# Attention mix as three products of rounded parts, in a decoder layer on one core

**Profile.** The page is one execution under the profiler, slowest core; times in us unless marked ns, Lnnn a source line. Parts: engine busy times, 40 slices in busy tenths (PEclk is TensorE's granted clock), DMA queues, the critical chain, the costliest instruction groups (busy, mean ns, idle before and its releaser), DMA issues. The chain is left out here.

```text
span 858.7 us, 15560 instructions
## 1 busy us (share of the span) xinstructions
PE 828.0 (96%) x5032; PEld 683.5 (80%) x5032; DVE 654.8 (76%) x1284; ACT 521.3 (61%) x1376; POOL 561.1 (65%) x563
## 2 busy tenths in 40 slices
PE   6899999999999999999999999999999998899998
PEld 5888888888888888888888888888887874356666
DVE  7777777778777877787778777867777889888874
ACT  4656575657565656565656565656566544777672
POOL 4748676768585858586767676767677662655551
PEclk9999999999999999999999999999999999999999
DMA  9320011001100110011001100110001000000001
GB/s 285 108 87 26 26 37 37 26 25 38 39 26 25 38 38 26 26 37 38 25 25 39 37 26 25 40 36 25 27 25 38 14 0 1 1 1 14 25 15 48
DMA packets 26928, 31.69 MB, mean 37 GB/s; under 512 B 2640, under 2 KB 15440, under 8 KB 26848
## 3 DMA queue, kind: packets, MB, share of 16 engines
q1 hardware_dynamic: 26848, 30.69, 11.8%
HBM read 28.59 MB, written 2.10 MB: 36 GB/s over the span
## 5 line engine op out<-in xcount | busy, mean ns | idle before, releaser
L1896 POOL TENSOR_TENSOR qr<-qs,cst 128x512 f32<-128x512 f32 x64 | 83.1, 1299 | 144.3 <-ACT qs L1111 144.3
L1111 ACT ACTIVATE qs<-bank 128x512 f32<-128x512 f32 x64 | 38.3, 599 | 119.1 <-PE bank L604 119.1
L602 PE MATMUL bank<-wq_hi,hT_hi 128*128 128x512 f32 x256 | 109.7, 429 | 0.0
L1119 ACT ACTIVATE eq<-qs,qmx 128x128 f32<-128x128 f32 x256 | 99.8, 399 | 14.1 <-DVE qmx L1510 14.1
L671 PE MATMUL bank<-wo_hi,oF 128*128 128x512 f32 x256 | 104.0, 406 | 0.0
L604 PE MATMUL bank<-wq_hi,hT_lo 128*128 128x512 f32 x256 | 100.8, 394 | 0.0
L672 PE MATMUL bank<-wo_lo,oF 128*128 128x512 f32 x256 | 100.6, 393 | 0.0
L603 PE MATMUL bank<-wq_lo,hT_hi 128*128 128x512 f32 x256 | 99.9, 390 | 0.0
L1510 DVE TENSOR_REDUCE qmx<-qs 128x4 f32<-128x512 f32 x64 | 43.8, 684 | 72.6 <-ACT qs L1111 72.5
L1889 POOL TENSOR_TENSOR qswap<-qs,cst 128x256 f32<-128x256 f32 x128 | 91.7, 738 | 0.0
L563 PE MATMUL bank<-wkv_hi,hT_hi 128*128 128x256 f32 x256 | 86.7, 338 | 2.1 <-DVE hT_lo L1460 1.1
(11 more groups left out here) (232 smaller groups left out, 2325.0 us busy)
## 6 DMA issues: line engine op xcount, KB each, us to landing
raw<-in_Wq SPq DMA_DIRECT2D x32, 256.0 KB, 2.8
raw<-in_Wo SPq DMA_DIRECT2D x32, 256.0 KB, 2.7
xs<-in_x SPq DMA_DIRECT2D x8, 256.0 KB, 5.9
raw<-in_Wk SPq DMA_DIRECT2D x16, 128.0 KB, 2.4
raw<-in_Wv SPq DMA_DIRECT2D x16, 128.0 KB, 2.7
ctx_sb<-in_ctxT SPq DMA_DIRECT2D x4, 512.0 KB, 8.3
out_x<-fin SPq DMA_DIRECT2D x7, 256.0 KB, 2.0
raw<-in_AT SPq DMA_DIRECT2D x4, 256.0 KB, 2.6
```

The source lines that it names most:

```text
L602: pe.matmul(Qp[:, :], hi[c], wq_hi[k % 2][:, c, :], start=(c == 0), stop=False)
L1119: op = act.activation(eq[:, g, :], qs[:, g, :], ACT.Exp, bias=qmx[:, g:g + 1], accum_out=qsm[:, g:g + 1])
L1896: pool.tensor_tensor(qr[:, :, :], qs[:, :, :], table(K_COS, GRP), ALU.mult).then_inc(qrope_a, 1)
```

**Timings so far.**

- time, median of 3 runs: 861.05 us (860.68 to 863.38)
- the profiled execution: 860.61 us, span 858.7 us
- PE busy: 828.0 us, 96%
- PE weight loads (PEld): 683.5 us, 80%
- VectorE (DVE) busy: 654.8 us, 76%
- ACT busy: 521.3 us, 61%
- GpSimd (POOL) busy: 561.1 us, 65%
- granted TensorE clock: 0.996

**Reference program.**

```python
qs = softmax(q); ks_ = softmax(k); gs = log_sigmoid(g) / GATE_NORM
o_lin = gla_scan(qs, ks_, v, gs)            # gated linear attention
y = sliding_window_attn(rope(q), rope(k), v)  # softmax in a window of 64
o_ = 0.5 * y + 0.5 * o_lin
o_ = o_.astype(bfloat16).astype(float32)
x = x + o_ @ Wo
```

**Modification.** The sum of scores stays in PSUM (join writes in place). ACT rounds it to pT_hi (hi_p), DVE subtracts to get pT_lo (lo_p). The values are rounded on ACT (hi_v) and their remainder is made on POOL (lo_v), early in the step. The mix becomes three fp32r products in place of one fp32 product, and moves from behind the windowed scores to the end of the step on PE, behind the linear scores and the first decays of a quad. ACT's list is put in another order, POOL finishes the keys' rotation one step earlier, and the values' ring and some buffers and semaphores are merged. The core of the diff:

```diff
...
@@ -175,18 +175,20 @@
     g_hi = sb("g_hi", [P, HALF, D], F32R)
     g_lo = sb("g_lo", [P, HALF, D], F32R)
     kr = sb("kr", [P, HALF, D])
-    kswap = sb("kswap", [P, HALF, D])
     ksT = sb("ksT", [P, HALF, P])
-    v = sb("v", [P, VR * HALF, D])
+    v = sb("v", [P, VR * 2, D])
     qs = sb("qs", [P, GRP, D])
     eq = sb("eq", [P, GRP, D])
     qr = sb("qr", [P, GRP, D])
-    qswap = sb("qswap", [P, GRP, D])
+    swap = sb("swap", [P, GRP, D])
     qrT = sb("qrT", [P, NB, GRP, BLK])
     qdT = sb("qdT", [P, NB, GRP * BLK])
     pw = sb("pw", [P, NB * (P + BLK)])
     lT = sb("lT", [P, NB * P])
-    pT = sb("pT", [P, NB * P])
+    pT_hi = sb("pT_hi", [P, NB * P], F32R)
+    pT_lo = sb("pT_lo", [P, NB * P], F32R)
+    v_hi = sb("v_hi", [P, 2, D], F32R)
+    v_lo = sb("v_lo", [P, 2, D], F32R)
     ob = sb("ob", [P, GRP, P], BF16)
     oF = sb("oF", [P, GRP, P], F32R)
     cst = sb("cst", [P, K_AB])
...
@@ -656,9 +659,11 @@
             mm.then_inc(pT_ps, 1)
 
         def mix(n):
-            pe.wait_ge(pT_ok, n + 1)
-            pe.wait_ge(v_ok, n // 2 + 1)
-            pe.matmul(PO[:, :], v[:, n % (VR * HALF), :], pT[:, :], start=True, stop=True).then_inc(o_ps, 1)
+            pe.wait_ge(pT_lo_ok, n + 1)
+            pe.wait_ge(v_lo_ok, n + 1)
+            pe.matmul(PO[:, :], v_hi[:, n % 2, :], pT_hi[:, :], start=True, stop=False)
+            pe.matmul(PO[:, :], v_hi[:, n % 2, :], pT_lo[:, :], start=False, stop=False)
+            pe.matmul(PO[:, :], v_lo[:, n % 2, :], pT_hi[:, :], start=False, stop=True).then_inc(o_ps, 1)
 
         def project_o(n):
             k, b = n // B, n % B
...
@@ -776,7 +781,7 @@
             if steps(n, 2):
                 if n == 2:
                     pe.wait_ge(router_ok, 1)
-                    pe.wait_ge(pads_ok, 2)
+                    pe.wait_ge(pads_ok, 3)
                 transpose_p(n - 2)
             if w in (1, 2) and m_kv is not None:
                 project_kv(m_kv, w - 1, 0)
@@ -790,8 +795,6 @@
                 transpose_ks(m_turn)
             if steps(n, 1):
                 scores(n - 1)
-            if steps(n, 2):
-                mix(n - 2)
             if n == 1:
                 keys_values()
                 router_matrix()
@@ -803,6 +806,8 @@
                 linear_scores(n - 1)
             if w == 3 and m_turn is not None:
                 decays(m_turn, 0)
+            if steps(n, 2):
+                mix(n - 2)
 
         def xtranspose(t):
             pe.wait_ge(xn_ok, t + 1)
@@ -927,16 +932,16 @@
         transpose_p(N - 2)
         scores(N - 1)
         query(0)
-        mix(N - 2)
         xscores(0, 0)
         project_o(N - 3)
+        mix(N - 2)
         xscores(0, 1)
         linear_scores(N - 1)
         transpose_p(N - 1)
         query(1)
         xscores(0, 2)
+        project_o(N - 2)
         mix(N - 1)
-        project_o(N - 2)
         xtranspose(0)
         xscores(0, 3)
         vtranspose(0)
@@ -1054,9 +1059,9 @@
                 act.wait_ge(gabs_ok, m)
                 act.wait_ge(krope_b, m)
             act.activation(kall[:, 2 * pair:2 * pair + 2, :], kv[:, :, 0, :], ACT.Copy).then_inc(kall_ok, 1)
-            if pair == 0 and m >= VR:
-                act.wait_ge(o_ps, HALF * (m - VR + 1))
-            at_v = HALF * (m % VR) + 2 * pair
+            if 2 * m + pair >= VR:
+                act.wait_ge(v_lo_ok, 2 * (2 * m + pair - VR + 1))
+            at_v = 2 * ((2 * m + pair) % VR)
             act.activation(v[:, at_v:at_v + 2, :], kv[:, :, 1, :], ACT.Copy, scale=0.5).then_inc(v_ok, 1)
 
         def gate_abs(m):
@@ -1136,6 +1141,18 @@
                 act.wait_ge(of_ok, n)
             act.activation(ob[:, :, :].rearrange("p h (i t) -> p i h t", i=NB),
                            PO[:, :].rearrange("p (i h t) -> p i h t", i=NB, h=GRP), ACT.Copy).then_inc(ob_ok, 1)
+
+        def hi_p(n):
+            act.wait_ge(pT_ok, n + 1)
+            if n:
+                act.wait_ge(o_ps, n)
+            act.activation(pT_hi[:, :], PO[:, :], ACT.Copy).then_inc(pT_hi_ok, 1)
+
+        def hi_v(n):
+            act.wait_ge(v_ok, n // 2 + 1)
+            if n >= 2:
+                act.wait_ge(o_ps, n - 1)
+            act.activation(v_hi[:, n % 2, :], v[:, n % (VR * 2), :], ACT.Copy).then_inc(v_hi_ok, 1)
 
         def widen(n):
             act.wait_ge(ob_ok, n + 1)
@@ -1222,18 +1239,20 @@
                 copy_krT(m_turn)
             if steps(n, 1):
                 copy_qrT(n - 1)
+            if steps(n, 1):
+                hi_v(n - 1)
             if steps(n, 0):
                 exp_q(n)
+            if w == 0 and m_dec is not None:
+                exp_dec(m_dec, 2)
+            if steps(n, 2):
+                hi_p(n - 2)
             if n == N - 1:
                 rsqrt2(0)
             if units:
                 hi(units[0])
-            if w == 0 and m_dec is not None:
-                exp_dec(m_dec, 2)
             if w == 3 and m_turn is not None:
                 copy_ksT(m_turn)
-            if steps(n, 2):
-                copy_o(n - 2)
             if n == 1:
                 act.wait_ge(router_ps, 1)
                 act.activation(router[:, :, :], PO[:, 0:C * E_NUM].rearrange("p (c e) -> p c e", c=C),
@@ -1242,28 +1261,31 @@
                 exp_dec(m_dec, 3)
             if steps(n, 1):
                 exp_s(n - 1)
-            if steps(n, 2):
-                widen(n - 2)
             for u in units[1:]:
                 hi(u)
-            if w == 3:
-                if m_turn is not None:
-                    exp_dec(m_turn, 0)
-                m = quad(n, 5)
-                if m is not None and m >= 1:
-                    gate_abs(m)
-                    gate_exp(m)
             if w == 0:
                 m = quad(n, 4)
                 if m is not None and m >= 1:
                     exp_k(m)
                     gate_ln(m)
+            if w == 2 and m_kv is not None:
+                copy_kv(m_kv, 1)
+            if w == 3 and m_turn is not None:
+                exp_dec(m_turn, 0)
+            if steps(n, 2):
+                copy_o(n - 2)
+                widen(n - 2)
             if w == 1:
                 m = quad(n, 3)
                 if m is not None and m >= 1:
                     gate_hi(m)
-            if w in (1, 2) and m_kv is not None:
-                copy_kv(m_kv, w - 1)
+                if m_kv is not None:
+                    copy_kv(m_kv, 0)
+            if w == 3:
+                m = quad(n, 5)
+                if m is not None and m >= 1:
+                    gate_abs(m)
+                    gate_exp(m)
         def normalise3(b):
             act.wait_ge(ve3_ok, b + 1)
             act.activation(ln3[:, :], ve3[:, :], ACT.Ln).then_inc(norm3, 1)
@@ -1347,13 +1369,16 @@
             act.activation(fs[:, :], f_of[b][:, :], ACT.Copy, scale=SCALING).then_inc(fs_ok, 1)
 
         copy_qrT(N - 1)
+        hi_p(N - 2)
         copy_query(0)
         exp_s(N - 1)
+        hi_v(N - 1)
+        xexp(0)
         copy_o(N - 2)
         widen(N - 2)
-        xexp(0)
         xexp(1)
         copy_query(1)
+        hi_p(N - 1)
         copy_o(N - 1)
         widen(N - 1)
         copy_xt(0, 0)
@@ -1555,9 +1580,13 @@
         def join(n):
             dve.wait_ge(pT_ps, n + 1)
             dve.wait_ge(lin_ok, n + 1)
+            dve.tensor_tensor(PO[:, :], PO[:, :], lT[:, :], ALU.add).then_inc(pT_ok, 1)
+
+        def lo_p(n):
+            dve.wait_ge(pT_hi_ok, n + 1)
             if n:
                 dve.wait_ge(o_ps, n)
-            dve.tensor_tensor(pT[:, :], PO[:, :], lT[:, :], ALU.add).then_inc(pT_ok, 1)
+            dve.tensor_tensor(pT_lo[:, :], PO[:, :], pT_hi[:, :].bitcast(F32), ALU.subtract).then_inc(pT_lo_ok, 1)
 
         def residual(n):
             b = n % B
...
@@ -1680,6 +1709,8 @@
                 residual(n - 3)
             if steps(n, 0):
                 recip_q(n)
+            if steps(n, 2):
+                lo_p(n - 2)
             if steps(n, 1):
                 softmax_s(n - 1)
                 if n == N - 1:
@@ -1806,8 +1837,9 @@
         normalise2(0)
         decay_q(N - 1)
         join(N - 2)
+        normalise2(1)
+        lo_p(N - 2)
         softmax_s(N - 1)
-        normalise2(1)
         sum_s(N - 1)
         xmax(0)
         residual(N - 3)
...
@@ -1896,10 +1929,11 @@
             pool.tensor_tensor(qr[:, :, :], qs[:, :, :], table(K_COS, GRP), ALU.mult).then_inc(qrope_a, 1)
             if n:
                 pool.wait_ge(qrope_ok, n)
-            swapped_sin(qs, qswap, GRP).then_inc(qrope_b, 1)
+            pool.wait_ge(krope_ok, min((n + 8) // 4, NQ) if n else 1)
+            swapped_sin(qs, swap, GRP).then_inc(qrope_b, 1)
             pool.wait_ge(qrope_a, n + 1)
             pool.wait_ge(qrope_b, n + 1)
-            pool.tensor_tensor(qr[:, :, :], qr[:, :, :], qswap[:, :, :], ALU.add).then_inc(qrope_ok, 1)
+            pool.tensor_tensor(qr[:, :, :], qr[:, :, :], swap[:, :, :], ALU.add).then_inc(qrope_ok, 1)
 
         def normalise_q(n):
```

(44 more changed lines are left out.)

**Estimate beforehand.** The prediction took PE, busy all the time in the loop, as the bound. Its terms, -12.8 - 3 + 14 + 1 = -1 us, meant no change: 860 us, with a range of 850 to 869 us.

**After the run.** Change in run time: +2.6%.

The kernel after takes 884.9 us (883.84 to 885.59) against 862.2 us for the kernel before in the same comparison: a ratio of 1.0263, 95% interval 1.0238 to 1.0287. It is slower by 22.7 us. The profiled execution has a span of 882.9 us, 24.2 us more than before.

What follows compares the result with a forecast made beforehand.

Steps and rivals of the forecast that it cites:

- That PE's list sets the time of the loop: In the attention loop PE is busy all the time, so what its list loses or gains counts.
- The saving of the products: Mix on PE: three fp32r products take 0.69 us against 0.89 us, saving 0.20 us in each of 64 steps, 12.8 us.
- The gain of 3 us by earlier first decays: Second decays of a quad lose a short wait, estimated at 0.2 us in each of 15 quads, 3 us.
- The lost cover: With the mix moved, PE waits on work it had covered: about 0.5 us with w = 3, some 0.3 with w = 0.
- the wait for the turned keys: Step with w = 3: keys' copy, behind hi_v and hi_p, ends near 415.6, PE arrives at 415.03; stall about 0.5 us.
- the wait for the last decays: Step with w = 0: with hi_v ahead of the decays' exponential, the quad's last decays wait some 0.3 us.
- VectorE's lateness: One more full-width DVE pass per step makes the next step's maximum late after w = 3, put at 0.15 us.
- the strongest way to a slower kernel: DVE's lateness after w = 3 costs half a microsecond or more per quad, about 868 us; chance of slower 0.33.
- The end: The tail after the loop gets two more DVE passes, about 1 us.

**Why the prediction was wrong.**

The prediction was no change, 860 us with a range of 850 to 869 us; the kernel took 884.9 us against 862.2 us. Below, a step is one of the 64 passes of the attention loop, four steps make a quad, and w = n % 4 is a step's place in its quad.

**Main cause.** The new VectorE pass that makes the remainder of the probabilities costs 14.0 of the 22.7 us: with that pass left out and PE's work kept, the kernel took 870.9 us. Of this, 8.3 us lie in the steps 8 to 55, and 7.9 of them in the steps with w = 1, through a chain that touches neither the mix nor the probabilities; 4.5 us lie in the last eight steps and the tail. The pass lengthens VectorE's list, so the gate of the next keys at the end of that list in every fourth step is late; ScalarE waits for the gate and only then copies keys and values out of the bank that PE's next projection writes. Before, the copy ended 0.06 us ahead of PE's load, of which 0.04 us pass even where the load waits for the copy, so it had next to nothing to spare; after, the load waits up to 1.08 us. With the gate moved ahead of the weights' remainders in VectorE's list, and nothing else, the kernel took 873.0 us, 11.9 us less.

**That PE's list sets the time of the loop** held in the main: PE's busy time rose by 2.2 us, its idle time by 22.0 us, and the losses found in the loop are waits of PE. But in the steps with w = 1 the chain of the values had already come to the same moment as PE's list before the change: such a step took 11.44 us, and with the gate moved ahead 11.28 us.

**The saving of the products** was put at 0.20 us a step, 12.8 us. The direction was right, the size was off: three rounded products hold PE for 0.78 us, not 0.69, as the first product behind fp32 products takes 0.32 us; the 0.08 us of it that had been paid by the next projection is then saved there. A step without any of the waits is 0.15 us shorter, which would make 9.6 us over 64 steps. In the steps with waits the saving is not seen, since PE only comes earlier to a wait.

**The gain of 3 us by earlier first decays** did not come in that size. The second decays hold PE for 7.43 - 6.95 = 0.48 us before and 7.87 - 7.47 = 0.40 us after (times from the queries' copy of step 35), 0.08 us in each of 15 quads, about 1 us; 0.2 us had been forecast. The waits from which that was taken are waits of the weight loads: the one of this step is 0.23 us long before, and the product behind it still starts 0.23 us behind the one ahead of it.

**The lost cover** was seen rightly and sized somewhat low: the wait for the turned keys was put at 0.5 us and the step grew by 0.44; the wait for the last decays was put at 0.3 us and the step grew by 0.30. With the 0.15 us that the products save beside them, these are 0.59 and 0.45 us. The first belongs to ScalarE's rounding of the probabilities: taking that pass away as well gave 866.7 us, 4.3 us less than without the remainder alone, and shortened that step from 10.31 to 9.85 us. The second comes mostly with the move of the mix, which alone took 865.1 us, 3.0 us more than before.

**The step that failed** is VectorE's lateness. It was put at 0.15 us a quad, by looking at one place, the maximum of the step behind w = 3, and half a microsecond there was named as the strongest way to a slower kernel. The lateness was real, but it ended at another place: the values' copy, with 0.54 and 1.07 us in turn (growth of the step, 0.39 and 0.92 us, plus the 0.15 us saved), about 0.8 us a quad. That this copy had next to nothing to spare stood in the trace before and was not read.

**The end** was put at 1 us. From the copy of the queries of step 56 on, the kernel after takes 232.3 us against 225.1: 7.1 us more. With the remainder's pass left out it is 227.7 us, so 4.5 us of it are that pass; in the trace PE waits there up to 1.07 us for the remainder, because the last steps have no projection of keys and values between the scores and the mix. The other 2.6 us are not taken apart.

In the terms of the sum, with 15 quads, the misses are by estimate 10 us for VectorE's lateness, 6 for the end, 3.5 for the lost cover, 3 for the products and 2 for the second decays: some 25 us, the distance from 860 to 885 us.

Not settled: why the kernel without both passes is no faster than the one with the move alone (866.7 against 865.1 us, with intervals that overlap), although its products are the shorter ones. Its trace shows the saved time turned into waits for the values' copy and, in the steps with w = 0, for GpSimd's normalised queries; which of GpSimd's new and moved passes makes these late was not tried.

**What to carry to other kernels.**

A pass added to an engine that is 76% busy is not free because the engine has room on average: follow that engine's list from the new pass to its end, and for each result behind it look up by how much it was early for its reader. The chain that broke here had 0.02 us to spare at most and lay in another part of the list. Where a pass must be added, put what other engines wait for soonest ahead of what is needed later: that order alone was worth 11.9 us here (8 to 14 us by its interval).

**What the runs showed of the hardware.**

An fp32 product of 512 columns held PE for 0.89 us and an fp32r product for 0.23 us, so three fp32r products are worth little against one fp32 product (0.78 against 0.89 us). The first fp32r product behind fp32 products took 0.31 to 0.32 us until the next one started. A subtraction into an fp32r tile of 128x128 took 0.46 us on GpSimd (median of 64), a copy into one 0.32 us on ScalarE (median of 64).
